# Reordering the first stage of a token and routing kernel on all its engines, with the expert index cast to fp32

## What was changed

GpSimd's three elementwise passes become neighbours, behind a wait for the round's scan on VectorE; the gamma pass moves from lag 3 to lag 2, and the gathers are split in two pairs, ahead of and behind the passes. VectorE does its two-operand passes for lags 3 and 5 first, then its statistics and searches; `mark_slots` moves behind `shift`, and `read_rank` and `sum_rank` move in between `spread` and `shift`. The expert index is copied to a fp32 tile, which `hot` is then compared with. ScalarE normalizes the gathered rows first; TensorE's order follows.

```diff
--- before.py
+++ after.py
@@ -181,6 +181,7 @@
         slot_0 = sb("slot_0", [T, NT, 2])
         at = sb("at", [T, 2, 2 * C, CAP], BF16)
         tagged = sb("tagged", [T, 2, C, 2, 2, E], BF16)
+        expert = sb("expert", [T, 2, C, 2])
         hot = sb("hot", [T, 2, C, 2, E], BF16)
         mask = sb("mask", [T, 2, C, E], BF16)
         rank_e = sb("rank_e", [T, C, 2, E])
@@ -251,11 +252,11 @@
 
         @block.gpsimd
         def _(pool):
-            def gather(s):
-                if s.after(4):
+            def gather(s, first, past):
+                if first == 0 and s.after(4):
                     pool.wait_ge(gathered[s.q4], s.b4 * 64)
                     pool.wait_ge(normed, s.b - 3)
-                for c in range(C):
+                for c in range(first, past):
                     pool.indirect_dma_start(
                         out=g[:, s.q4, c, :], out_offset=None, in_=io["L0_tok_emb_table"],
                         in_offset=bass.IndirectOffsetOnAxis(ap=ids_t[:, s.tile() + c:s.tile() + c + 1], axis=0),
@@ -285,14 +286,17 @@
                 pool.tensor_tensor(rstd[:, now.q2, :, :], spread[:, :, :], half_down[:, :, :], ALU.pow).then_inc(rstd_ready, 1)
 
             def body(it):
-                if s := it(3):
+                if s := it(0):
+                    gather(s, 0, 2)
+                if s := it(5):
+                    pool.wait_ge(scanned, s.b + 1)
+                if s := it(2):
                     scale_by_gamma(s)
-                if s := it(0):
-                    gather(s)
-                if s := it(2):
                     add_beta(s)
                 if s := it(8):
                     tag_tile(s)
+                if s := it(0):
+                    gather(s, 2, C)
                 root(it.now)
 
             pipeline(pool, LAST, body)
@@ -353,6 +357,11 @@
                 now = it.now
                 if now.after(1):
                     act.wait_ge(shift_ready, now.b)
+                if s := it(2):
+                    act.wait_ge(gathered[s.q4], s.b4 * 64 + 64)
+                    if s.after(2):
+                        act.wait_ge(h_summed, s.b - 1)
+                    norm(now, 0, gn[:, s.q2, :, :], lambda c: g[:, s.q4, c, :], normed)
                 if s := it(4):
                     if s.after(2):
                         act.wait_ge(xt_ready, s.b - 1)
@@ -363,21 +372,16 @@
                     norm(now, 2, x3[:, s.q4, :, :], h_rows(s), x3_ready)
                 if s := it(4):
                     copy_xt(s)
+                if s := it(8):
+                    tag_row(s)
                 if s := it(6):
                     copy_x3t(s)
-                if s := it(2):
-                    act.wait_ge(gathered[s.q4], s.b4 * 64 + 64)
-                    if s.after(2):
-                        act.wait_ge(h_summed, s.b - 1)
-                    norm(now, 0, gn[:, s.q2, :, :], lambda c: g[:, s.q4, c, :], normed)
                 if s := it(1):
                     scale_values(s)
                 if s := it(4):
                     gates(s)
                 if s := it(7):
                     scores(s)
-                if s := it(8):
-                    tag_row(s)
 
             pipeline(act, LAST, body)
             act.wait_ge(placed, B)
@@ -463,20 +467,20 @@
             def body(it):
                 if s := it(4):
                     transpose_x(s)
+                if s := it(5):
+                    transpose_scan(s)
                 if s := it(6):
                     transpose_x3(s)
                 if s := it(4):
                     gate_products(s)
-                if s := it(5):
-                    transpose_scan(s)
                 if s := it(7):
                     rank(s)
                 if s := it(6):
                     logits(s)
+                if s := it(8):
+                    place(s)
                 if s := it(7):
                     count_rest(s)
-                if s := it(8):
-                    place(s)
 
             pipeline(pe, LAST, body)
 
@@ -553,6 +557,10 @@
                                                  in_values=logit_ps[:T, c * D:c * D + E]))
                 return found
 
+            def experts_as_floats(s, found):
+                dve.wait_ge(dve_done, found)
+                return n.done(dve.tensor_copy(expert[:, s.q2, :, :], top_i[:, s.tile():s.tile() + C, 0:2]))
+
             def route(s, known):
 
                 dve.wait_ge(dve_done, known)
@@ -560,8 +568,9 @@
                     dve.wait_ge(row_tagged, s.b - 1)
                     dve.wait_ge(tile_tagged, s.b - 1)
                 lit = n.done(dve.tensor_tensor(
-                    hot[:, s.q2, :, :, :], expert_no[:, :].unsqueeze(1).unsqueeze(1).to_broadcast([T, C, 2, E]),
-                    bc(top_i[:, s.tile():s.tile() + C, 0:2], 3, E, [T, C, 2, E]), ALU.is_equal))
+                    hot[:, s.q2, :, :, :].rearrange("p c k e -> p (c k) e"),
+                    bc(expert_no[:, :], 1, 2 * C, [T, 2 * C, E]),
+                    bc(expert[:, s.q2, :, :].rearrange("p c k -> p (c k)"), 2, E, [T, 2 * C, E]), ALU.is_equal))
                 dve.wait_ge(dve_done, lit)
                 dve.tensor_tensor(mask[:, s.q2, :, :], hot[:, s.q2, :, 0, :], hot[:, s.q2, :, 1, :],
                                   ALU.add).then_inc(masked, 1)
@@ -592,49 +601,43 @@
             def body(it):
                 now, rows, summed, scanning, routed = it.now, it(1), it(3), it(5), it(7)
                 if summed:
-                    scaled = scale_rows(summed)
+                    sum_h(summed, scale_rows(summed))
+                if scanning:
+                    scan_gates(scanning, flow(scanning))
                 if rows:
                     dve.wait_ge(gathered[rows.q4], rows.b4 * 64 + 64)
-                    taken = take_stats(lambda c: g[:, rows.q4, c, :], 0)
-                if summed:
-                    sum_h(summed, scaled)
-                if rows:
-                    fold_stats(0, now, taken)
-                if summed:
-                    dve.wait_ge(h_summed, summed.b + 1)
-                    taken = take_stats(h_rows(summed), 1)
+                    g_taken = take_stats(lambda c: g[:, rows.q4, c, :], 0)
                 if routed:
                     top_two(routed)
                 if summed:
-                    fold_stats(1, now, taken)
+                    dve.wait_ge(h_summed, summed.b + 1)
+                    h_taken = take_stats(h_rows(summed), 1)
                 if routed:
-                    known = top_experts(routed)
-                if scanning:
-                    flown = flow(scanning)
-                if scanning:
-                    scan_gates(scanning, flown)
+                    found = top_experts(routed)
+                if rows:
+                    fold_stats(0, now, g_taken)
+                if routed:
+                    known = experts_as_floats(routed, found)
+                if summed:
+                    fold_stats(1, now, h_taken)
                 if routed:
                     route(routed, known)
                 if scanning:
                     add_scan(scanning)
-                if routed:
-                    read_rank(routed)
-                if scanning:
                     dve.wait_ge(scan_added, scanning.b + 1)
-                    taken = take_stats(h_rows(scanning), 2)
-                if routed:
-                    sum_rank(routed)
-                if scanning:
-                    fold_stats(2, now, taken)
+                    fold_stats(2, now, take_stats(h_rows(scanning), 2))
                 dve.wait_ge(dve_done, n.now())
                 if now.after(1):
                     dve.wait_ge(rstd_ready, now.b)
                 dve.tensor_scalar(spread[:, :, :], moments[:, now.q2, :, :, 1], EPS, None, ALU.add).then_inc(stats_ready, 1)
                 if routed:
-                    mark_slots(routed)
+                    read_rank(routed)
+                    sum_rank(routed)
                 dve.wait_ge(rstd_ready, now.b + 1)
                 dve.scalar_tensor_tensor(out=shift[:, now.q2, :, :], in0=moments[:, now.q2, :, :, 0], scalar=-1.0,
                                          in1=rstd[:, now.q2, :, :], op0=ALU.mult, op1=ALU.mult).then_inc(shift_ready, 1)
+                if routed:
+                    mark_slots(routed)
 
             pipeline(dve, LAST, body, count=n)
 
```

## The program it belongs to

```python
h = layer_norm(emb_table[gene]) * gamma_g + beta_g + layer_norm(w_val * value + b_val)
xn = layernorm(h)
gates, cands = sigmoid(xn @ Wg.T + bg), tanh(xn @ Wc.T + bc)
h = h + scan(1 - gates, gates * cands)          # along the 500 tokens
x = layernorm(h)
scores = sigmoid(x @ gate_w.T)                  # 64 experts
top_scores, top_idx = top_k(scores, 2)
oh = one_hot(top_idx.reshape(-1), 64)
pos = take_along_axis(cumsum(oh, axis=0), top_idx.reshape(-1)[:, None], axis=1)[:, 0] - 1
buf = zeros((64, 256, 128)).at[top_idx.reshape(-1), pos].set(repeat(x, 2, axis=0), mode="drop")
...
# then the experts on buf, their weighted sum, and an attention block
```

## Where the time went without the edit

| | |
|---|---|
| profiled execution | 1827.7 us, span 1825.9 us |
| busy in the span | VectorE 1473.9 us (81%), TensorE 1368.9 (75%), GpSimd 1132.7 (62%), ScalarE 1104.0 (60%) |
| busy from 200 to 500 us | VectorE 279.17 us, GpSimd 206.14, TensorE 165.34, ScalarE 157.53 |
| L562 VectorE `hot`, 32 times | 72.5 us, mean 2266 ns |
| L636 VectorE `shift`, 40 times | 44.9 us, mean 1124 ns, idle before 70.2 us |
| L271 GpSimd beta pass, 200 to 500 us | mean 1280 ns |
| L259 GpSimd gathers, 128 times | 178.2 us, mean 1392 ns |
| VectorE `shift` waiting for GpSimd's `rstd`, 200 to 500 us | 15.3 us, 18 times |
| VectorE `rank_e` waiting for TensorE, 200 to 500 us | 3.5 us, 11 times, 0.3 us each at most |

### One profiled run, no edit

How to read it: one execution, slowest core, us unless ns; L and a number is a source line. 1 busy time by engine, 2 the same in 40 slices (tenths; PEclk the granted TensorE clock), 3 DMA queues, 4 the chain that set the end, 5 groups by cost and what they waited for, 6 DMA issues and landing times.

```text
span 1825.9 us, 25322 instructions
## 1 busy us (share of the span) xinstructions
PE 1368.9 (75%) x7435; PEld 704.5 (39%) x7435; DVE 1473.9 (81%) x3717; ACT 1104.0 (60%) x2374; POOL 1132.7 (62%) x963
## 2 busy tenths in 40 slices
PE   0245556555555599921699999999999999999996
PEld 0133334333334366610344444444444444444442
DVE  3489999999998455531689999999999999999883
ACT  1455545545553134411378878788887878878786
POOL 4866766766752677748567676666766667675211
PEclk9976676777777699965699999999999999999999
DMA  1011111111111277712564655646556464654530
GB/s 41 22 52 52 46 40 52 49 38 50 52 34 41 79 188 201 203 49 41 61 82 64 77 76 69 85 60 81 71 71 79 61 78 66 71 76 58 75 46 18
DMA packets 175124, 125.63 MB, mean 69 GB/s; under 512 B 53713, under 2 KB 169020, under 8 KB 174988
## 3 DMA queue, kind: packets, MB, share of 16 engines
q1 hardware_dynamic: 140172, 98.67, 33.0%
q0 software_dynamic: 34816, 25.35, 7.1%
HBM read 48.90 MB, written 32.96 MB: 45 GB/s over the span
## 4 chain that ended last, share of the span: by engine, by line
PE 26%; DVE 18%; issue 5%; DMA 2%; POOL 2%; SPq 1%; ACT 0%; POOLq 0%; ACTq 0%
DVE top L1456 11%; PE s_ps L1311 7%; PE max_ps L1298 7%; PE o_ps L1329 7%; DVE h L1474 3%; DMA q_st<-top_rows 2%; PE misc L1287 2%; POOL y_pairs L1141 2%; PE misc L1279 1%; DVE top_parts L1464 1%; DVE o L1503 1%; SPq L1212 1%; DVE c_stats L1482 1%; DVE c_mom L1489 1%; DVE o_inv L1498 1%
## 5 line engine op out<-in xcount | busy, mean ns | idle before, releaser
L1374 ACT ACTIVATE p<-s_ps 125x500 f32<-125x500 f32 x1024 | 553.1, 590 | 163.2 <-PE s_ps L1311 154.1
L1456 DVE TENSOR_REDUCE top<-max_ps 125x2 f32<-125x1000 f32 x512 | 599.7, 1189 | 61.9 <-PE max_ps L1298 56.7
L1298 PE MATMUL max_ps<-k_st,q_st 96*125 96x500 bf16 x1024 | 389.4, 384 | 28.4 <-DVE top L1456 15.5
L1311 PE MATMUL s_ps<-q_st,k_st 98*125 98x500 bf16 x1024 | 401.4, 393 | 11.3 <-DMA q_st<-top_rows 7.5
L1141 POOL DMA_INDIRECT y_pairs<-y_slots,slots_i x256 | 328.3, 1283 | 72.0 <-issue 72.0
L1329 PE MATMUL o_ps<-p,v 125*17 125x500 f32 x2048 | 264.0, 588 | 0.3
L1311 PEld LDWEIGHTS s_ps<-q_st,k_st 98*125 98x125 bf16 x1024 | 137.9, 135 | 296.4 <-ACT p L1374 201.8
L259 POOL DMA_INDIRECT g<-in_L_tok_emb_table,ids_t x128 | 178.2, 1392 | 56.7 <-issue 51.1
L285 POOL TENSOR_TENSOR rstd<-spread,half_down 125x12 f32<-125x12 f32 x40 | 92.0, 2301 | 171.9 <-DVE spread L632 171.8
L330 ACT ACTIVATE xn<-h,shift,rstd 125x128 f32<-125x128 f32 x128 | 52.7, 482 | 223.8 <-DVE shift L636 223.8
L432 PE MATMUL a_bank<-ident,xn 125*128 125x125 f32 x128 | 35.1, 429 | 203.6 <-ACT xn L330 203.6
(11 more groups left out here) (181 smaller groups left out, 2696.4 us busy)
## 6 DMA issues: line engine op xcount, KB each, us to landing
q_st<-q_parts SPq DMA_DIRECT2D x192, 125.0 KB, 5.2
k_st<-k_parts SPq DMA_DIRECT2D x192, 125.0 KB, 7.5
y_slots<-y SPq DMA_DIRECT2D x32, 256.0 KB
x_rows<-x SPq DMA_DIRECT2D x32, 250.0 KB
x_t<-x_t SPq DMA_DIRECT2D x32, 250.0 KB, 3.9
xt<-x_t SPq DMA_DIRECT2D x32, 250.0 KB
out_h<-res SPq DMA_DIRECT2D x32, 250.0 KB
w<-in_L_ffn_w SPq DMA_DIRECT2D x96, 64.0 KB
```

Of the source, the lines that this page charges most:

```text
L1298: last = pe.matmul(max_ps[:T, t % 2, k, :L], q_st[:NROW, s.q4, head, c * T:(c + 1) * T], k_st[:NROW, s.q4 ^ 1, head, :], start=True, stop= ...
L1311: pe.matmul(s_ps[:T, k, :L], k_st[:, s.q4 ^ 1, head, c * T:(c + 1) * T], q_st[:, s.q4, head, :], start=True, stop=True).then_inc(products, 1)
L1374: act.activation(p[:, t // 4 % 2, t % 4, k, :], s_ps[:T, k, :L], ACT.Exp, scale=float(D) ** -0.5).then_inc(exps, 1)
L1456: dve.tensor_reduce(top[:, t // 8, t // 2 % 4, t % 2 * 2:t % 2 * 2 + 2], max_ps[:T, t % 2, :, :L], axis=AX.X, op=ALU.max, negate=True).the ...
```

## Expected

VectorE bounds the first stage before, a loop through GpSimd after, at 14.7 us a round; 53 us from full rounds and about 12 from the ends, later stages unchanged, give 1763 us, range 1747 to 1786.

## Measured

New time over old: 0.9656, so faster.

The kernel takes 1765.22 us (median of 4 runs, 1764.59 to 1766.89) against 1828.01 us before: ratio 0.9656, interval 0.9639 to 0.9673, or 62.8 us less. 1763 us was forecast, between 1747 and 1786.

A forecast was written before the change was run, and what follows sets the result against it.

The forecast's parts named there:

- The main cause: First stage: VectorE's two-operand passes stand still during GpSimd's elementwise passes; 2.1 us back at `hot`, about 1.0 at `shift`.
- The cast buys nothing: Copying the expert index to fp32 for `hot` gains nothing itself and adds some 0.1 us.
- VectorE's 13.9 us a round: VectorE's first-stage round after the stalls won back, with 0.1 us paid for the cast and about 0.3 for `rstd`.
- the named limit: First-stage loop through GpSimd: `rstd`, VectorE's work to the scan, GpSimd's passes, two gathers; 14.7 us a round.
- The count: First-stage gain: some 25 full rounds give 53 us, at 2.1 us each, and rounds at both ends about 12 more.
- The slower way: VectorE's statistics, maxima, searches also stop for GpSimd's 3.6 us of passes, cancelling 3.2 us won: about 1838 us; slower 0.05.

## Looking back

### Why the prediction was right, and which of its steps were not

**The main cause was right: waiting inside VectorE's instructions.** The forecast read `hot` (2.79 us) and `shift` (1.23 us) as short passes held up by GpSimd's elementwise passes, and expected 2.1 and 1.0 us a round back once these run beside statistics and searches. They gave 2.12 and 1.07, the main cause of the 62.8 us won. That this is the cause is shown by taking one wait away from the new kernel, so that GpSimd's passes run beside VectorE's scalings and not behind the scan: with every order of instructions kept, the four scalings took 5.36 us instead of 1.13, a round 18.74 instead of 14.95, and the kernel 1870.05 us (one run) instead of 1765.22, slower than the 1829.98 of the kernel before.

**The cast buys nothing: right in sign, too cheap.** Put into the kernel before, it left `hot` at 2.79 us and the time at 1829.97 us, ratio 1.0009 (0.9999 to 1.002). Taken out of the new kernel, it left 1759.12 us, 6.1 us faster. It was priced at 0.1 us a round; it costs 0.47 there, since it stands beside the tagging pass and is held to its end (0.55 us, 0.17 where GpSimd does not work elementwise).

**The step that failed: VectorE's 13.9 us a round.** The forecast took the durations won off the old round and came to this. It measured 14.95. The missing 1.05 are the copy (0.4 more than priced), marks that take 1.91 us beside gathers instead of 1.66 (0.17 more from start to start), and about 0.5 from passes that now follow directly on what they depend on, where the old order had independent work in between. The durations of the old kernel hid that overlap, and a new order does not keep it.

**So the named limit was wrong too.** A loop through GpSimd (scan, three passes, two gathers, the power, and VectorE's work from there to the scan) was to set the round at 14.7 us. In the new kernel GpSimd waits 0.51 us for VectorE's variances in each full round, so VectorE's chain sets it, with the power that VectorE waits for in it. The loop was sized well, though: with the cast out, the power starts as the gathers end, GpSimd does not wait for VectorE there, and the round is 14.75 us. The forecast of 1763 us held because the chain came out only 0.2 us above the loop, and that was luck: one more microsecond on the chain would have cost 24 us in the full rounds alone (an estimate from their number) and put the time above the range's 1786.

**The count was right in sum, not in split.** 53 us in full rounds (25 of 2.1 us) and 12 at the ends were forecast. There are 24 full rounds, of 16.89 us before, and each gave 1.94 us, 46.5 together; the 15 intervals at the ends gave 15.6, about 1 us each.

**The slower way did not come.** Statistics, maxima and searches beside GpSimd's passes take what they take elsewhere (four statistics 0.84 and 0.85 us, no single one over 0.30). But the reason given, that one-operand work does not stop, was too wide: the one-operand copy did stop, and so, at the end of a gather, did two marks in a row (669 and 540 ns, 280 as a rule).

**Whose order it is.** With GpSimd's order put back alone the kernel took 1790.75 us: 25.5 of the 62.8 us gone, by `shift` held again (1.24 us instead of 0.17), and 37 still won. With VectorE's put back alone it took 1838.36 us, all of the gain gone and 10 more, because VectorE then waits 2.37 us a round for TensorE's ranks and `mask` is held (1.24 us instead of 0.29). So VectorE's new order is worth more than half of the gain even with GpSimd's old one; GpSimd's new order adds the rest, and without VectorE's it wins nothing. ScalarE's and TensorE's new orders were in both kernels, and no run shows what they are worth.

The Trainium skill, SBUF — State Buffer, section "Who interferes with whom", says that VectorE and GpSimd share one pair of ports as an exclusive lock, that a VectorE instruction with two SBUF inputs contends with a GpSimd instruction that reads SBUF, and that whichever issues first blocks the other. The traces agree: `hot` and `mask` with both inputs in SBUF were held (2.79 and 1.24 us), the sum with one input in PSUM was not (0.68 us beside the beta pass), and with `hot` ahead it was the gamma pass that lasted longer (1.62 instead of 1.27 us). How long a hold lasts does not follow from the order of issue alone: in the kernel before, `hot` started 1.19 us ahead of the tagging pass, behind the start of the beta pass, and was held to the end of both, while `mask`, started in the gamma pass, ended 0.15 us behind it although the beta pass followed at once. No run shows what decides between the two.

### What to carry to other kernels

A short pass whose end falls on the end of another engine's pass, or just behind it, may be held, and part of its busy time may be a wait; compare it with the same pass in a round where the other engine is idle before you blame its types. When you lay two engines' orders beside each other, pair GpSimd's elementwise passes with VectorE's statistics, searches and reads of PSUM, pin the pairing with a wait (here worth 105 us, by one run without it), and leave independent work between passes that depend on each other. Do not count a tiny copy in such a stretch as free: beside the tagging pass it took 0.55 us instead of 0.17.

### What was not expected of the hardware

A copy with one operand and 8 numbers per partition is held by GpSimd's tagging pass (0.17 us to 0.55), and so are, at the end of a gather, an add of 12 numbers per partition (0.17 us to 0.32, in the kernel without the cast) and two marks in a row (280 ns to 669 and 540). Beside gathers, scalings with two SBUF operands ran at full speed (337 to 348 ns each in the kernel after), though these two one-operand marks did not; and the marks ran at full speed beside the power (1.66 us for eight). The Trainium skill, SBUF — State Buffer, section "Who interferes with whom", has copy, cast and tensor_scalar among the operations that can take both port pairs and so contend, where their operands allow it, and infers that a gather's descriptors need the write side, which two-operand passes leave free. The held copy, add and marks, and the free scalings, agree; that the marks beside the power were not held is not explained by any run here, nor are the 0.9 us by which one scaling was held before the passes began.
